# Patch tokens, a long convolution and a mixture of experts on one core: three more token blocks leave the shared stage and are worked as half chunks between the routed units

## The chip, the core and the metric

The kernel runs on one core of one Trainium2 chip. The metric is the device time of one launch in microseconds (us). A core has a matrix engine (TensorE, in the profile PE, with PEld for its weight loads), a vector engine (VectorE, DVE), a scalar engine (ScalarE, ACT), a general engine (GpSimd, POOL) that here also sends rows to places read from a list (scatter), and a queue of transfers (SyncE, SP). Each works off its own instructions in order, and they hand over by semaphores. On-chip memory has 128 partitions; the matrix engine writes to accumulation banks (PSUM) that VectorE and ScalarE read.

## The reference

64 images of 224x224 pixels are cut into 196 patches each, which with one class token gives 12,608 tokens of width 192. A long convolution is added; then comes the feed-forward part that this change is about.

```
probs = jax.nn.softmax(x @ router_w, axis=-1)
gates, idx = jax.lax.top_k(probs, TOPK_ROUTED)          # 2 of 8 experts
g = jax.nn.silu(jnp.einsum('bsd,edh->bseh', x, w_gate))  # h = 192
u = jnp.einsum('bsd,edh->bseh', x, w_up)
expert_out = jnp.einsum('bseh,ehd->bsed', g * u, w_down)
routed = jnp.einsum('bse,bsed->bsd', dense_g, expert_out)
shared = jax.nn.silu(x @ ws_gate) * (x @ ws_up) @ ws_down  # hidden 768
alpha = jax.nn.sigmoid(x @ sg_w + sg_b)
return alpha * shared + (1.0 - alpha) * routed
```

So each token goes through one shared expert of hidden width 768 and through the two of eight routed experts (hidden width 192) that a router picks for it. Here x is the normalised token row, and the result is added to the row.

## The kernel before

Work on tokens is cut into 25 **blocks** (`NBLK`) of 512 tokens (`BT`; four tiles of 128, the last block has three). The program runs through stages; this change touches the last three.

**The shared stage** (`shared_expert`) does two things at once. For every block it makes what the routed experts need ("routing"): VectorE adds the halves of the row (`add`, L1353), POOL makes the inverse deviation (`rstd`, L1284 to L1291, result `nb`), ACT normalises (`normal`, L1204) and rounds the high half to 16 bits (`x_high`, L1212), POOL makes the low half (`x_low`, L1296 and L1297), PE transposes (L1110), ACT copies the transposed rows to one of `XR` places (`x_out`, L1219 and L1223), PE makes the router's products (L1122), VectorE picks experts (`logits`), PE counts ranks (L1132), VectorE turns them into row addresses (`read_ranks` L1406 and `slots`, ending in L1442), and POOL scatters the rows to DRAM with two sends a tile, eight a block (`send`, L1308 and L1310). POOL's order in the body of block p is: two tiles of p sent, `rstd` of block p+2, one tile, `x_low` of p+2, the last tile.

Beside this, for the first `NOW` = 20 blocks, it works the shared expert in **chunks**: a chunk is one block and 128 of the 768 hidden columns, six to a block (`NSH`). A chunk is on PE `up` (ten products of 512 columns, L1145), on ACT `silu` (L1233) and `high` (L1239), on VectorE `hidden` (L1492) and `low` (L1497), then on PE `down` (twelve products of 192 columns, L1160); after a block's sixth, VectorE adds its output (`token_out`, L1504). PE runs `up` two chunks ahead of `down`.

How the two are woven is the list `PACE`: in period p (one per block) so many chunks are worked, and the routing steps stand at fixed chunks i of it. PE transposes block p+1 at i = 2, `normal` and `x_high` of p+1 stand on ACT at i = 0, the router at i = 3. `slots(p)` stands at chunk `turn(p)`: 1, or 2 behind a period of four chunks. `add` stands at the last but one chunk of a period. Before, `PACE` is 5, 5, 4 eight times and then 8, 120 chunks in all. In the last period, at i = 3, VectorE makes the table of units (L1454 to L1484); from it SP learns where to write eight transfers of filler rows (L1096), and the stage ends when all engines, and these, are done.

**The routed stage** (`routed_experts`) works **units**: 512 rows of one expert. With these inputs there are 52. Of them 48 (`STRAIGHT`) are written out, the rest are in a loop. In body i PE makes `up(i)` (15 products of 512 columns, L1652), then `down(i-1)` (20 products of 192, L1668); ACT makes two silus and two rounded copies (L1697 to L1705), VectorE two products and two differences (L1783 to L1791), then for unit i-1 the token numbers and gates (`meta`, L1754 to L1764) and half of the scaled output (`y_out`, L1772; ACT makes the other half, L1691). POOL sends unit i-1 with a small marking instruction (L1722) and four sends (L1726). There are two output buffers, so `down(i)` waits for both halves of `y_out(i-1)`, and POOL waits for both before it sends.

**The last stage** (`finish`) works the shared expert for the last `NLATE` = 5 blocks, 30 chunks, while POOL and VectorE add the routed parts to all rows and SP stores them.

The program is made of these functions:

## Time and profile before

| | us |
|---|---|
| median of 3 runs | 1275.32 (1271.84 to 1276.77) |
| the profiled execution's own time | 1265.87 |
| its span, first to last instruction | 1264.0 |
| shared stage (first up, last token_out) | 327.8 to 775.3 |
| routed stage (first up, last send's marking) | 780.7 to 1145.6 |
| last stage (first up, last product) | 1160.7 to 1258.6 |

All times of a row are read from the start of the span. In a row of the timeline the bracket says how long the engine had been idle before the instruction and what ended it. "issue" means that the profile shows nothing that was waited for, "remote" that the release came from outside what it can name. A matmul's start is measured, its length is a model; so products are priced here by the distance of their starts.

### The profile page before, as it was taken

What the parts mean: (1) busy time and instruction counts of PE and PEld (TensorE: products, weight loads), DVE (VectorE), ACT (ScalarE), POOL (GpSimd) and SP (SyncE); (2) the same over time, 40 slices, a digit from 0 to 9 for tenths busy, and PEclk for the clock granted to TensorE, in tenths of its full rate; (3) what the DMA queues carried; (4) which work ended last, traced back from release to release, by engine and by line L of the source; (5) the groups of instructions that cost most, each with busy time, mean ns of one, the idle gap of its engine ahead of it and who ended that gap; (6) DMA issues with size and microseconds to landing.
All of it is one profiled execution on the core that took longest, in us unless ns stands there. A gap on an engine that the chain in (4) does not pass through costs nothing. (4 is left out here: it accounts for less than half of the span.)

```text
span 1264.0 us, 24364 instructions
## 1 busy us (share of the span) xinstructions
PE 1044.1 (83%) x7867; PEld 719.3 (57%) x7868; DVE 867.9 (69%) x2637; ACT 537.2 (42%) x1023; POOL 648.7 (51%) x682
## 2 busy tenths in 40 slices
PE   5978997784699998999999996877778877773997
PEld 5867886683366655656666653444444444441555
DVE  6999776322487888978878763665665656651998
ACT  1234534222455565655555532444444444431332
POOL 0134412000377776777777760566666666643543
PEclk9988999787699999999999997999999899986999
DMA  8767786867994435443333126545545455333997
GB/s 295 241 231 262 238 261 157 208 137 172 200 210 137 118 92 133 135 116 96 99 102 93 52 81 175 121 102 127 121 98 126 105 118 126 87 77 105 308 305 239
DMA packets 285967, 196.08 MB, mean 155 GB/s; under 512 B 178840, under 2 KB 264602, under 8 KB 285590
## 3 DMA queue, kind: packets, MB, share of 16 engines
q1 hardware_dynamic: 251152, 142.46, 43.7%
q0 software_dynamic: 19488, 39.17, 9.1%
q10 hardware_dynamic: 15206, 12.93, 4.0%
q8 instruction: 66, 1.08, 0.4%
q14 instruction: 55, 0.45, 0.1%
HBM read 100.52 MB, written 74.65 MB: 139 GB/s over the span
## 5 line engine op out<-in xcount | busy, mean ns | idle before, releaser
L1726 POOL DMA_INDIRECT parts<-unit_yu,unit_token x208 | 217.5, 1046 | 69.9 <-issue 62.1
L1310 POOL DMA_INDIRECT routed<-rows_w,slot x198 | 215.8, 1090 | 65.6 <-issue 65.6
L1160 PE MATMUL pso<-ffn_w_hi,hh 128*128 128x192 f16 x480 | 119.3, 248 | 23.9 <-DVE hl L1497 17.6
L1492 DVE SCALAR_TENSOR_TENSOR hf<-psu,sg 128x512 f32<-128x512 f32 x120 | 82.9, 690 | 81.2 <-ACT sg L1233 39.6
L1233 ACT ACTIVATE sg<-psg 128x512 f32<-128x512 f32 x120 | 71.9, 599 | 142.8 <-PE psg L1145 96.0
L454 POOL TENSOR_TENSOR e_rs<-e_ve,mhalf 98x8 f32<-98x8 f32 x16 | 49.8, 3113 | 139.2 <-DVE e_ve L692 132.5
L1160 PE MATMUL pso<-ffn_w_hi,hl 128*128 128x192 f16 x480 | 119.0, 248 | 0.0
L1160 PE MATMUL pso<-ffn_w_lo,hh 128*128 128x192 f16 x480 | 119.0, 248 | 0.0
L1145 PE MATMUL psg<-xt,ffn_w_hi 128*128 128x512 f16 x360 | 118.5, 384 | 0.0
L1145 PE MATMUL psu<-xt,ffn_w_hi 128*128 128x512 f16 x360 | 117.9, 382 | 0.0
L1652 PE MATMUL u_gate<-unit_xtu,ffn_w_hi 128*128 128x512 f16 x156 | 55.6, 413 | 60.8 <-issue 35.1
L524 PE MATMUL ps<-w,area 128*98 128x192 f32 x528 | 100.6, 335 | 0.0
L402 ACT ACTIVATE u<-spare,e_nb,e_rs 98x192 f32<-98x192 f32 x124 | 56.1, 535 | 92.3 <-POOL e_nb L456 73.3
L1145 PE MATMUL psg<-xt,ffn_w_lo 128*128 128x512 f16 x240 | 92.1, 384 | 0.0
L1145 PE MATMUL psu<-xt,ffn_w_lo 128*128 128x512 f16 x240 | 91.7, 382 | 0.0
L1691 ACT ACTIVATE unit_yu<-u_out,unit_gates 128x192 f32<-128x192 f32 x104 | 38.1, 417 | 125.8 <-remote 78.3
L1497 DVE TENSOR_TENSOR hl<-hf,hh 128x512 f16<-128x512 f32 x120 | 90.7, 756 | 0.3 <-ACT hh L1239 0.3
L524 PEld LDWEIGHTS ps<-w,area 128*98 128x98 f32 x528 | 83.3, 169 | 5.3
L1783 DVE SCALAR_TENSOR_TENSOR unit_h<-u_up,stage 128x512 f32<-128x512 f32 x52 | 36.0, 692 | 60.9 <-remote 21.3
L1239 ACT CAST hh<-hf 128x512 f16<-128x512 f32 x120 | 73.7, 614 | 7.1 <-DVE hf L1492 4.9
L1921 POOL TENSOR_TENSOR end_part<-end_part 128x768 f32<-128x768 f32 (+1 forms) x25 | 47.4, 1899 | 55.8 <-DMA end_part<-parts 55.8
L1668 PE MATMUL u_out<-ffn_w_hi,unit_h0h 128*128 x208 | 51.8, 249 | 25.9 <-DVE unit_yu L1772 25.9
(245 smaller groups left out, 2806.9 us busy)
## 6 DMA issues: line engine op xcount, KB each, us to landing
end_part<-parts SPq DMA_DIRECT2D x48, 384.0 KB, 5.6
area<-in_xa_dram SPq DMA_DIRECT2D x33, 392.0 KB, 5.1
area<-in_xb_dram SPq DMA_DIRECT2D x33, 392.0 KB, 6.0
resid<-spare ACTq DMA_DIRECT2D x32, 294.0 KB
hin<-resid SPq DMA_DIRECT2D x24, 384.0 KB
yin<-mixed SPq DMA_DIRECT2D x96, 96.0 KB
spare<-in_xa_dram SPq DMA_DIRECT2D x15, 392.0 KB, 6.3
spare<-in_xb_dram SPq DMA_DIRECT2D x15, 392.0 KB, 7.4
```

Source lines behind the costliest of these rows:

```text
L402: last = nc.scalar.activation(u[0:HALF, n % 2, GI * g + n // 2], h[g % NH][:, n // 2, n % 2], ACT.Identity, bias=nb[g % NH][:, n], scale=r ...
L524: nc.tensor.matmul(out, xa[(C * g + c) % NSLOT][:, t], w32[:, c], start=(plain and c == 0 and k == 0), stop=False, skip_group_check=True)
L1145: last = nc.tensor.matmul(ps[:, m % 2], wt[:, k, cols], xt[b % XR][:, x], start=(a == 0), stop=(a == 4))
L1160: last = nc.tensor.matmul(o, hx[m % 2][:, ts], wd[k][:, m], start=(a == 0 and m == 0 and t % 2 == 0), stop=(a == 2 and m == NSH - 1), skip ...
L1233: nc.scalar.activation(sg[c % 2][:], psg[:, c % 2], ACT.Silu, scale=1.0 / SCALE).then_inc(s["sg_ready"], 1)
L1239: nc.scalar.copy(hh[c % 2][:], hf[c % 2][:]).then_inc(s["hh_ready"], 1)
L1310: nc.gpsimd.indirect_dma_start(out=routed[:, :], out_offset=bass.IndirectOffsetOnAxis(ap=slot[q][:, k, t:t + 1], axis=0), in_=rows_w[q][:, ...
L1492: nc.vector.scalar_tensor_tensor(out=hf[i][:], in0=psu[:, i], scalar=1.0 / SCALE, in1=sg[i][:], op0=ALU.mult, op1=ALU.mult).then_inc(s["hf ...
L1497: nc.vector.tensor_tensor(hl[c % 2][:], hf[c % 2][:], hh[c % 2][:], ALU.subtract).then_inc(s["hl_ready"], 1)
L1652: last = nc.tensor.matmul(ps[:], w[part][:, bass.ds(col + off, 128)], x[:, c], start=(m == 0), stop=(m == 4))
L1668: last = nc.tensor.matmul(o, h[q][:, k * 128:(k + 1) * 128], w[part][:, bass.ds(col + off, D)], start=(m == 0 and k % 2 == 0), stop=(m == ...
L1726: nc.gpsimd.indirect_dma_start(out=parts[:, :], out_offset=bass.IndirectOffsetOnAxis(ap=token[q][:, k:k + 1], axis=0), in_=y[q][:, k, :], ...
```

## The change

`NLATE` goes from 5 to 8, so the shared stage works 17 blocks, 102 chunks; it still routes all 25. `PACE` becomes four chunks in each of 24 periods and six in the last. `turn(p)` is then 2 in every period but the first.

Of the eight late blocks the first three (`HOSTED`) are worked in the routed stage, as **guests**: a guest is half of a chunk's tokens (256), 36 in all, each hosted by a unit i below 47 with i % 4 != 3. On PE a guest is ten products of 256 columns between `up(i)` and `down(i-1)`, and behind `down(i)` one body later, six products of 192. ACT gets a silu and a copy, VectorE a product (`hfx`), a difference (`hlx`) and, at every sixth guest, two output additions. The other five late blocks stay in the last stage, which keeps its 30 chunks; only its counts on the semaphores are shifted, since they are shared with the guests now.

Transposed rows get a ninth place (`XR` = 9), which lies in the tensor `area` behind the sums kept there; block 8 waits once for the stores out of `area`.

```
-NLATE = 5
+NLATE = 8
+HOSTED = 3
 NOW = NBLK - NLATE
-PACE = [5, 5, 4] * ((NBLK - 1) // 3) + [8]
-XR = 8
+LATE = NOW + HOSTED
+PACE = [4] * (NBLK - 1) + [6]
+XR = 9
...
+HALVES = 2 * HOSTED
+GUESTS = NSH * HALVES
+GUEST_OF = {i: n for n, i in enumerate([i for i in range(STRAIGHT - 1) if i % 4 != 3][:GUESTS])}
+HB = BT // 2
...
+                if b == XR - 1:
+                    act.wait_ge(s["area_out"], 64)
...
+            def guest_up(j):
+                b, half, m = guest_place(j)
+                cols, ts = slice(m * 128, (m + 1) * 128), slice(half * HB, (half + 1) * HB)
+                if j >= 2:
+                    pe.wait_ge(late["hf_ready"], j - 1)
+                for k in range(2):
+                    prods = ((wa[0], 0), (wa[1], 0), (wa[0], 2), (wb[0], 1), (wb[1], 1))
+                    for a, (wt, x) in enumerate(prods):
+                        last = nc.tensor.matmul(gps[:, j % 2, k * HB:(k + 1) * HB], wt[:, k, cols],
+                                                t["xt"][b % XR][:, x, ts], start=(a == 0), stop=(a == 4))
+                last.then_inc(late["g_ps"], 1)
+            def guest_down(j):
+                b, half, m = guest_place(j)
+                pe.wait_ge(late["hl_ready"], j + 1)
+                if m == 0 and j:
+                    pe.wait_ge(late["out_ready"], j // NSH)
+                for k in range(2):
+                    for a, (hx, r) in enumerate(((hhx, 0), (hhx, 1), (hlx, 0))):
+                        last = nc.tensor.matmul(gpo[:, k * D:(k + 1) * D], hx[j % 2][:, k * 128:(k + 1) * 128],
+                                                wd[r][:, m], start=(a == 0 and m == 0 and k == 0),
+                                                stop=(a == 2 and m == NSH - 1), skip_group_check=True)
+                last.then_inc(late["down_ps"], 1)
             def body(i, q, k, landed):
                 up(i, k, landed)
+                if guest(i) is not None:
+                    guest_up(guest(i))
                 if not (isinstance(i, int) and i == 0):
                     down(i - 1, 1 - q)
+                if isinstance(i, int) and guest(i - 1) is not None:
+                    guest_down(guest(i - 1))
...
+                j = guest(i)
+                if j is not None:
+                    act.wait_ge(late["g_ps"], j + 1)
+                    if j >= 2:
+                        act.wait_ge(late["hf_ready"], j - 1)
+                    nc.scalar.activation(sgx[j % 2], gps[:, j % 2, 0:HB], ACT.Silu,
+                                         scale=1.0 / SCALE).then_inc(late["sg_ready"], 1)
                 if not (isinstance(i, int) and i == 0):
                     y_out(i - 1, 1 - q)
+                if j is not None:
+                    act.wait_ge(late["hf_ready"], j + 1)
+                    if j >= 2:
+                        act.wait_ge(late["down_ps"], j - 1)
+                    nc.scalar.copy(hhx[j % 2][:], hfx[j % 2]).then_inc(late["hh_ready"], 1)
...
+                if isinstance(i, int) and guest(i - 2) is not None:
+                    guest_out(guest(i - 2))
+                j = guest(i)
+                if j is not None:
+                    dve.wait_ge(late["sg_ready"], j + 1)
+                    dve.wait_ge(late["g_ps"], j + 1)
+                    if j >= 2:
+                        dve.wait_ge(late["hl_ready"], j - 1)
+                    nc.vector.scalar_tensor_tensor(out=hfx[j % 2], in0=gps[:, j % 2, HB:2 * HB], scalar=1.0 / SCALE,
+                                                   in1=sgx[j % 2], op0=ALU.mult,
+                                                   op1=ALU.mult).then_inc(late["hf_ready"], 1)
                 if not (isinstance(i, int) and i == 0):
                     meta(i - 1, 1 - q)
                     y_out(i - 1, 1 - q)
+                if j is not None:
+                    dve.wait_ge(late["hh_ready"], j + 1)
+                    nc.vector.tensor_tensor(hlx[j % 2][:], hfx[j % 2], hhx[j % 2][:],
+                                            ALU.subtract).then_inc(late["hl_ready"], 1)
```

**ACT in the shared stage**, from the copy of a block's transposed rows (chunk 2 of a period, where `slots` now stands on VectorE as well) to the next block's `normal` (L1204, in the changed file L1214). Before, in a period of five chunks:

```order
L1219 COPY xt<-psx 128x1024
L1223 COPY xt<-psx 128x512
L1233 ACTIVATE sg<-psg 128x512
L1239 CAST hh<-hf 128x512
L1233 ACTIVATE sg<-psg 128x512
L1239 CAST hh<-hf 128x512
L1233 ACTIVATE sg<-psg 128x512
L1239 CAST hh<-hf 128x512
L1204 ACTIVATE xn<-area,nb,rs 128x192 x4
```

and now, in each period:

```order
L1231 COPY xt<-psx 128x1024
L1235 COPY xt<-psx 128x512
L1245 ACTIVATE sg<-psg 128x512
L1251 CAST hh<-hf 128x512
L1245 ACTIVATE sg<-psg 128x512
L1251 CAST hh<-hf 128x512
L1214 ACTIVATE xn<-area,nb,rs 128x192 x4
```

One chunk less lies between the place where the addresses of a block are made and the place where ACT asks for the inverse deviation that POOL makes behind that block's first four sends.

**VectorE in the routed stage**, one body from the first product of its unit (`unit_h0`). Before:

```order
L1783 SCALAR_TENSOR_TENSOR unit_h0_1<-u_up,stage0 128x512
L1786 SCALAR_TENSOR_TENSOR unit_h1_1<-u_short,stage0 64x512
L1789 TENSOR_TENSOR unit_h0l1<-unit_h0_1,unit_h0h1 128x512
L1791 TENSOR_TENSOR unit_h1s1<-unit_h1_1,unit_h1s1 64x512
L1754 SCALAR_TENSOR_TENSOR unit_shift<-unit_words,expert,unit_span 128x4
L1757 SCALAR_TENSOR_TENSOR unit_gate_part<-unit_words,expert 128x4
L1763 TENSOR_TENSOR unit_token0<-unit_shift,unit_words 128x4
L1764 TENSOR_TENSOR unit_gates0<-unit_gate_part,unit_words 128x4
L1772 TENSOR_SCALAR unit_yu0<-u_out,unit_gates0 128x192 x2
```

and now, in a body that hosts a guest:

```order
L1864 SCALAR_TENSOR_TENSOR unit_h0_1<-u_up,stage0 128x512
L1867 SCALAR_TENSOR_TENSOR unit_h1_1<-u_short,stage0 64x512
L1870 TENSOR_TENSOR unit_h0l1<-unit_h0_1,unit_h0h1 128x512
L1872 TENSOR_TENSOR unit_h1s1<-unit_h1_1,unit_h1s1 64x512
L1881 SCALAR_TENSOR_TENSOR stage1<-guest_up,stage1 128x256
L1822 SCALAR_TENSOR_TENSOR unit_shift<-unit_words,expert,unit_span 128x4
L1825 SCALAR_TENSOR_TENSOR unit_gate_part<-unit_words,expert 128x4
L1831 TENSOR_TENSOR unit_token0<-unit_shift,unit_words 128x4
L1832 TENSOR_TENSOR unit_gates0<-unit_gate_part,unit_words 128x4
L1840 TENSOR_SCALAR unit_yu0<-u_out,unit_gates0 128x192 x2
L1889 TENSOR_TENSOR unit_guest_hl0<-stage1,unit_guest_hh0 128x256
```

The guest's product, which reads what PE made for the guest, stands ahead of the token numbers, the gates and the scaled output of the unit before.

## Rows read from the trace of the kernel before

**Rows 1.** The page: the span.

```profile
span 1264.0 us, 24364 instructions
```

**Rows 2.** Stretches: length, busy PE, PEld, DVE, ACT, POOL, granted clock, DMA share, GB/s.

```profile
500.00:600.00 100.00, 94.21 (x799) 60.16 (x797) 83.26 (x327) 57.46 (x106) 76.60 (x82) 1.00 0.43 113
...
900.00:1000.00 100.00, 80.60 (x522) 47.43 (x520) 59.85 (x148) 44.06 (x87) 65.47 (x74) 0.95 0.52 116
```

**Rows 3.** Line L1442 (slots), all of it: durations, first and last start.

```profile
L1442 DVE CAST slot<-slotf x25: 171/172/269, 340.5 to 750.0; 128x8 uint32<-128x8 f32 x24, 128x6 uint32<-128x6 f32 x1
```

**Rows 4.** Timeline of VectorE: slots of blocks 12, 13, then of 15, 16.

```profile
547.79 0.17 DVE L1442 CAST slot<-slotf 128x8 uint32<-128x8 f32 x1
...
565.07 0.17 DVE L1442 CAST slot<-slotf 128x8 uint32<-128x8 f32 x1
...
599.99 0.17 DVE L1442 CAST slot<-slotf 128x8 uint32<-128x8 f32 x1
...
611.66 0.69 DVE L1492 SCALAR_TENSOR_TENSOR hf<-psu,sg 128x512 f32<-128x512 f32 x1
...
614.72 0.17 DVE L1442 CAST slot<-slotf 128x8 uint32<-128x8 f32 x1
```

**Rows 5.** Timeline of POOL over the same block.

```profile
600.25 0.19 POOL L1308 TENSOR_TENSOR carry<-eps 128x1 f32<-128x1 f32 x1 [0.41 <-DVE slot L1442]
...
605.13 0.97 POOL L1310 DMA_INDIRECT routed<-rows_w,slot  x1 [0.30 <-issue]
...
608.01 0.20 POOL L1291 TENSOR_TENSOR nb<-nm,rs 128x4 f32<-128x4 f32 x1
...
612.03 1.15 POOL L1297 TENSOR_TENSOR rows_w<-xn,rows_w 128x512 f16<-128x512 f32 x1
...
614.90 0.97 POOL L1310 DMA_INDIRECT routed<-rows_w,slot  x1 [0.30 <-issue]
```

**Rows 6.** Timeline of ACT over the same block.

```profile
608.24 1.86 ACT L1204 ACTIVATE xn<-area,nb,rs 128x192 f32<-128x192 f32 x4
...
610.88 0.59 ACT L1233 ACTIVATE sg<-psg 128x512 f32<-128x512 f32 x1
```

**Rows 7.** Timeline of PE: the last of an up, the first and last of a down.

```profile
769.84 0.38 PE L1145 MATMUL psu<-xt,ffn_w_lo 128*128 128x512 f16 x1
770.06 0.25 PE L1160 MATMUL pso<-ffn_w_hi,hh 128*128 128x192 f16 x1
...
770.97 0.25 PE L1160 MATMUL pso<-ffn_w_hi,hl 128*128 128x192 f16 x1
```

**Rows 8.** Timelines of SyncE and VectorE at the end of the shared stage.

```profile
758.09 11.32 SPq L1096 DMA_DIRECT2D routed<-stage  x8
...
773.91 1.39 DVE L1504 SCALAR_TENSOR_TENSOR area<-pso,alpha,area 128x192 f32<-128x192 f32 x4 [1.26 <-PE pso L1160]
```

**Rows 9.** The routed stage: POOL's marking line L1722, and POOL's waits for the output.

```profile
L1722 POOL TENSOR_TENSOR unit_carry<-unit_const x52: 189/191/231, 795.1 to 1145.6; 128x1 f32<-128x1 f32 x52
...
POOL unit_carry L1722 <- DVE unit_yu L1772: 75.5, 26, 18.5
```

**Rows 10.** Timeline of the routed stage over two units: PE, VectorE and POOL.

```profile
897.18 0.25 PE L1668 MATMUL u_out<-ffn_w_lo,unit_h1s 128*128 x1
...
900.72 0.15 DVE L1764 TENSOR_TENSOR unit_gates<-unit_gate_part,unit_words 128x4 f32<-128x4 f32 x1
...
902.62 0.74 DVE L1772 TENSOR_SCALAR unit_yu<-u_out,unit_gates 128x192 f32<-128x192 f32 x2 [1.74 <-remote]
...
903.60 0.19 POOL L1722 TENSOR_TENSOR unit_carry<-unit_const 128x1 f32<-128x1 f32 x1 [2.02 <-DVE unit_yu L1772]
...
905.61 1.31 POOL L1726 DMA_INDIRECT parts<-unit_yu,unit_token  x1 [0.30 <-issue]
...
913.99 0.97 POOL L1726 DMA_INDIRECT parts<-unit_yu,unit_token  x1 [0.30 <-issue]
...
916.22 0.74 DVE L1772 TENSOR_SCALAR unit_yu<-u_out,unit_gates 128x192 f32<-128x192 f32 x2 [2.72 <-remote]
```

More of the change, by code:

```diff
@@ L896, in feed_forward @@
              "pairs": ctx.enter_context(nc.sbuf_tensor("pairs", [128, 1], U32)),
[L897 removed]
+             "xt": [ctx.enter_context(nc.sbuf_tensor(f"xt{i}", [128, 3, BT], F16)) for i in range(XR - 1)]
+             + [area[:, AREA_SUMS:AREA_SUMS + 3 * BT // 2].bitcast(F16).rearrange("p (c n) -> p c n", c=3)],
              "alpha": [ctx.enter_context(nc.sbuf_tensor(f"alpha{i}", [128, NT], F32)) for i in range(XR)],
@@ L900, in feed_forward @@
              + [x[:, 0:HELD * D].rearrange("p (t d) -> p t d", d=D) for x in (spare, area)]}
+        late = {name: ctx.enter_context(nc.semaphore("e_" + name)) for name in
+                ("g_ps", "u_ps", "sg_ready", "hf_ready", "hh_ready", "hl_ready", "down_ps", "out_ready")}
         shared_expert(nc, io, t, spare, area, block_stored, y_stored, weights, resid, mixed, routed, out, consts)
-        routed_experts(nc, t, weights, routed, parts)
-        finish(nc, t, weights, parts, out)
+        routed_experts(nc, t, late, weights, routed, parts)
+        finish(nc, t, late, weights, parts, out)
 def tiles(b):
@@ L1558, in _, with routed_experts @@
             token_out(NOW - 1)
-def routed_experts(nc, t, weights, routed, parts):
+def routed_experts(nc, t, late, weights, routed, parts):
     with ExitStack() as ctx:
@@ L1590, in routed_experts @@
         pso = ctx.enter_context(nc.psum_tensor("u_out", [128, 2, 512], F32))
+        gps = ctx.enter_context(nc.psum_tensor("guest_up", [128, 2, 512], F32))
+        gpo = ctx.enter_context(nc.psum_tensor("guest_out", [128, 512], F32))
+        wa, wb, wd = shared_weights(t)
+        sgx = [weights["stage"][1][:, i * HB:(i + 1) * HB] for i in range(2)]
+        hfx = [weights["stage"][1][:, (2 + i) * HB:(3 + i) * HB] for i in range(2)]
+        hhx = [sb(f"guest_hh{i}", [128, HB], F16) for i in range(2)]
+        hlx = [sb(f"guest_hl{i}", [128, HB], F16) for i in range(2)]
         names = ("x_in0", "x_in1", "x_in2", "x_in3", "w_in0", "w_in1", "w_in2", "w_in3", "parts_ready", "meta", "g_ps", "u_ps", "c_ps", "sg0_ready",
@@ L1613, in table, with guest, guest_place @@
             return eng.value_load(t["units"][0:1, row, bass.ds(i, 1)], min_val=lo, max_val=hi)
+        def guest(i):
+            return GUEST_OF.get(i) if isinstance(i, int) else None
+        def guest_place(j):
+            half, m = divmod(j, NSH)
+            return NOW + half // 2, half % 2, m
         def wait(eng, name, value):
@@ L1774, in y_out, with guest_out @@
                 last.then_inc(s["y_d"], 1)
+            def guest_out(j):
+                b, half, m = guest_place(j)
+                if m < NSH - 1:
+                    return
+                dve.wait_ge(late["down_ps"], j + 1)
+                for k in range(2):
+                    at = 2 * half + k
+                    sums = sums_of(t, b, NT)[:, at]
+                    last = nc.vector.scalar_tensor_tensor(
+                        out=sums, in0=gpo[:, k * D:(k + 1) * D], scalar=t["alpha"][b % XR][:, at:at + 1], in1=sums,
+                        op0=ALU.mult, op1=ALU.add)
+                last.then_inc(late["out_ready"], 1)
             dve.sem_inc(s["begun"], 1)
@@ L1794, in body, with finish @@
                     y_out(i - 1, 1 - q)
+                if j is not None:
+                    dve.wait_ge(late["hh_ready"], j + 1)
+                    nc.vector.tensor_tensor(hlx[j % 2][:], hfx[j % 2], hhx[j % 2][:],
+                                            ALU.subtract).then_inc(late["hl_ready"], 1)
             schedule(n, dve, body)
+            for i in (STRAIGHT, STRAIGHT + 1):
+                if guest(i - 2) is not None:
+                    guest_out(guest(i - 2))
             meta(2 * n - 1, 1)
             y_out(2 * n - 1, 1)
-def finish(nc, t, weights, parts, out):
+def finish(nc, t, late, weights, parts, out):
     with ExitStack() as ctx:
@@ L1964, in _ @@
                 if c % NSH == 1 and c > NSH:
-                    token_out(NOW + c // NSH - 1)
+                    token_out(LATE + c // NSH - 1)
                 elif c >= 2:
```

35 lines of the change are left out of this document (18 added, 17 removed).

## The prediction

> **What bounds the kernel now.** I read the span, then the stretches of 100 us, then the timelines of the engines that wait for each other, at one place of each stage that the change touches. Every sum is made against the profiled execution's own 1265.87 us, whose span is 1264.0 [rows 1]; the median of the runs shown, 1275.32, lies 9.45 above it, and I add this at the end.
>
> In the shared stage PE is busy 94.21 us of 100 at granted clock 1.00, VectorE 83, POOL 77 [rows 2]. That looks like a stage bound by PE, and a reader would then price a chunk at its PE time. Its rhythm speaks against it. `slots` stands once a block, 25 times from 340.5 to 750.0 [rows 3]: 409.5 over 24 gaps, 17.06 a block. On PE a chunk is ten products of 512 columns at 0.22 and twelve of 192; 770.06 to 770.97 are eleven steps, 0.083 each [rows 7]. So it is 2.2 + 1.0 = 3.2 at the most, 3.1 without rounding. Yet a gap with five chunks is 17.28 (547.79 to 565.07) and one with four is 14.73 (599.99 to 614.72) [rows 4]: 2.55 apart, less than a chunk.  What ties the blocks together is a ring of handovers: `slots` at 599.99; POOL starts its sends at 600.25, ends the fourth at 605.13 + 0.97 = 606.10 and has `nb` at 608.21 [rows 5]; ACT starts `normal` at 608.24, and its next silu is at 610.88 [rows 6]; VectorE's `hidden` is at 611.66, and the next `slots` at 614.72 [rows 4]. PE has some work ahead in store, so it looks busy all along this ring. POOL itself needs 600.25 to 614.90 + 0.97, 15.6 us, for a block's round [rows 5].
>
> The routed stage is another matter: 52 units from 795.1 to 1145.6 [rows 9], 350.5 over 51, 6.87 a unit. PE's own work there is 15 x 0.22 + 20 x 0.083 = 5.0 a unit, and it is busy 80.60 us of 100 [rows 2]. POOL waited 75.5 us in 26 pauses for the scaled output [rows 9], of which 18.5 is the start; the rest is 2.3 each. They come once in two units. Rows 10 show the pair: `down`'s last product starts at 897.18, the token numbers and gates are ready at 900.87, but `y_out` starts at 902.62, after 1.74 us released from outside what the profile names, and 5.2 us after that product must have ended; POOL starts at 903.60 after 2.02 of waiting. The next such `y_out` is at 916.22, 13.60 later, after 2.72 of waiting, and 1.26 us after the last of eight sends has ended (913.99 + 0.97 = 914.96) [rows 10]. In other words, PE's message that an output is ready arrives late, about 1.2 us after POOL has ended a run of sends. I take it as a fact of the rows, whatever its mechanism is.
>
> **The shared stage.** 18 chunks leave it, 18 x 3.1 = 56 us of PE's time. By PE alone that would be the gain. By the ring it is much less. In the changed file every period has four chunks, but `slots` stands at chunk 2 of each, and `normal` at chunk 0 of the next. From `slots` to `normal` the ring takes 599.99 to 608.24, 8.25, set by POOL and not by chunks [rows 4 to 6]. From `normal` to the silu behind it is 2.64 [rows 6]. From the silu to `slots` is 614.72 - 610.88 = 3.84, with `slots` at chunk 1 [rows 4, 6]; now one more chunk lies between. On VectorE that is a product and a difference of 128x512, 2 x 0.69 = 1.4 [rows 4]. So 14.73 + 1.4 = 16.1, and the output additions (1.39 for six chunks [rows 8], two thirds of that a block, a part of it on the ring) bring 16.4. Bounds: POOL's round of 15.6 plus its handover, 15.7, and no gain at all but for rounding, 17.0. The first gap stays as it is. So 23 x (17.0 - 16.4) = 14 us, between 0 and 30.
>
> The last period loses two chunks, 6.2 us of PE. But SP's eight issues for the filler rows end at 758.09 + 11.32 = 769.41 and must then land, and VectorE ends at 773.91 + 1.39 = 775.30 [rows 8]. The issues hang on the table of units, which stays at chunk 3 of that period. So 5.9 is the most, and with an estimated 3 us for landing it is 2.7. The ninth place for rows costs nothing here: its one wait is for stores made long before; without that cover it would be one stall of ACT in one block, 1 or 2 us. Together the shared stage gives **-17**, between -3 and -33.
>
> **The routed stage.** A guest on PE is ten products of 256 columns, half of 0.22 each, and six of 192 at 0.083 [rows 7]: 1.6. A body with a guest is 5.0 + 1.6 = 6.6 of the 6.87 that a unit takes. It fits beside POOL's work, barely; with the granted clock at 0.95 [rows 2] nothing is left over. ACT's two steps are between half of 0.59 and the whole [rows 6], I take 0.39; VectorE's two are between half of 0.69 and the whole [rows 4], I take 0.42, nearer to the half since the elements are half. All of this is on engines with idle time in their stretches [rows 2] and costs nothing as an average. What costs is the order. Once PE's late message arrives, VectorE had only `y_out` to do (0.74 [rows 10]), its gates being ready since 900.87. Now the guest's product stands ahead of them. It needs the guest's own PE message, held back in the same way, then ACT's silu, 0.39; then the product, 0.42; then the four small operations for token numbers and gates, 4 x 0.15 [rows 10], and only then `y_out`: 1.4, with a handover 1.5, all on POOL's path. This strikes only where the hold meets a hosting unit. The holds come every second unit. In this trace they meet odd bodies; of the 36 guests 12 stand in odd ones and 24 in even ones. 12 x 1.5 = **+18**, and with about 2 us for the stretch's first and last guests and the output additions in the loop's tail, +20. Bounds: 0, if the messages of the guest come before the hold, and +36 if the rhythm shifts by one.
>
> Sends have two durations. The one at 905.61 took 1.31 and the one at 913.99 took 0.97 [rows 10]; the longer one lies beside VectorE's differences of two on-chip operands. A guest adds one such difference. If each lengthens one send by 0.34 on POOL's path, 36 x 0.34 = 12 us; I put it at zero in the sum, since the difference now stands behind `y_out`, where it often meets POOL's small operation instead, and I keep 12 as a bound.
>
> The Trainium skill, "SBUF — State Buffer", section "SBUF: two separate sides", says why this could be: a VectorE operation with two SBUF inputs takes the port pair that it shares with GpSimd for its whole length. It speaks against this change, and by it the +12 would be in the sum, 12 us more. The same page says that PE never waits for these ports, so it doesn't account for the late messages of PE; by that rule alone the holds would be something else and the 18 would rest on the rows only.
>
> **The last stage** has the same 30 chunks and the same instructions, 0.
>
> **The sum** is -17 + 20 + 0 = +3: 1268.9 on the profiled execution's own time, 1278 on the median's.
>
> **The rivals.** *First, the guests ride free.* POOL's sends set the stage and each guest's message comes ahead of the hold, because `guest_up` stands ahead of `down(i-1)` on PE. Then 0 in the routed stage and -17 to -30 in the shared one: 1245 to 1258, and 1255 as its value, near the -17. For it: VectorE and ACT idle 40 and 56 us of 100 [rows 2]. Against: in rows 10 the hold began with products that also stand before the end of `down`.
>
> *Second, slower: the hold meets an even, hosting body in every pair.* Price 1.5 each, 24 times, +36, hence 1275.3 - 17 + 36 = 1294. It decides once the guest's 1.6 us on PE has shifted the phase by one unit; what speaks for it is that odd and even are alike but for guests, and that the two pauses of rows 10 lie two units apart without anything in the code that fixes which.
>
> *Third, the routing ring doesn't shorten.* A gap of 17.0 instead of 16.4 gives -3 in the shared stage, so 1275.3 - 3 + 20 = 1292. For it: what this ring does under 24 equal periods is in no row, and 16.4 is built on one gap. Against: that gap, 14.73, would need 2.3 us more for one more chunk, and a chunk costs the ring 2.55 at the most [rows 4], with the output additions in it.
>
> *Fourth, the ports.* Each guest's difference lengthens a send, 12 on top of the forecast: 1290. The page named above is its rule.
>
> **How the numbers follow.** A measurement of this kernel can tell about 0.5% from no change, 6.4 us: 1269 to 1282 is "same". The forecast, in which the terms about cancel, has 0.38, with its own range of 1266 to 1288 (of this same 0.26, slower 0.08, faster 0.04). Guests free: 0.28, faster. The second: 0.19, the third: 0.09, the fourth: 0.06, all slower (0.01 of them falls back into same). Faster 0.32, same 0.27, slower 0.41. The range that leaves out a tenth on each side, the lowest of the first rival and the highest of the second, is 1252 to 1298.
>
> **What would show it.** Right: `slots` about 16.4 us apart and first to last 395 us; the stage's last token_out near 758; in the routed stage units 7.25 us apart while guests run, POOL's pauses longer by 1.5 in every second one, with VectorE's guest product and the four small operations between PE's message and `y_out`. Free: units still at 6.87 and pauses of 2.3. Second rival: 7.6 a unit, every pause long. Third: `slots` at 17.0. Fourth: more sends of 1.31 in each round, on top of those pauses. It would all be wrong if PE, at 6.6 of 6.87, becomes the one that sets the unit, or if POOL's round of 15.6 grows when `slots` moves.

## The result and the profile after

The changed kernel takes 1299.32 us (median of 4 runs, 1294.75 to 1309.28) against 1276.05 of the kernel before (4 runs): a ratio of 1.0194 with a 95% interval of 1.0124 to 1.0264. It is slower by 1.9%. The forecast was 1278, its range ended at 1298, and 1292 to 1294 stood in it as two slower rivals. The changed kernel's profiled execution took 1301.84, 36 us more than that of before (1265.87 [rows 1]). A part of this distance is probably that of two chips: the median of before in this comparison is 1276.05, ten above its profiled execution, and the runs below differ as much from chip to chip.

The page and the two stretches of 100 us, in the columns of [rows 2]:

```profile
span 1300.0 us, 24848 instructions
...
500.00:600.00 100.00, 86.95 (x716) 54.97 (x715) 78.51 (x300) 51.67 (x94) 70.23 (x79) 0.95 0.40 111
900.00:1000.00 100.00, 88.57 (x628) 57.32 (x628) 62.17 (x154) 47.01 (x99) 56.33 (x68) 0.95 0.48 102
```

In the shared stage PE is less busy than before (86.95 for 94.21), as it should be with fewer chunks; but VectorE and POOL, whose work a block didn't change, are less busy too (78.51 for 83.26, 70.23 for 76.60). The blocks therefore pass more slowly. The line of `slots` (L1442 before, L1454 now) says so directly, against [rows 3]:

```profile
L1454 DVE CAST slot<-slotf x25: 171/172/173, 339.3 to 761.4; 128x8 uint32<-128x8 f32 x24, 128x6 uint32<-128x6 f32 x1
```

422.1 us for 24 gaps, 17.59 a block, where before had 17.06 and the forecast 16.4 or 395 in all. The end of the stage follows it, as SyncE's and POOL's timelines show (to hold against [rows 8]):

```profile
769.56 11.29 SPq L1106 DMA_DIRECT2D routed<-stage  x8
...
785.02 0.10 POOL L1799 MEMSET unit_const<- 128x1 f32 x1 [14.87 <-POOLq L940]
```

SyncE's issues of the filler rows end at 780.85, 19.5 behind the last `slots` (before: 769.41, 19.4 behind it). The second row is the first instruction of the routed stage, at 776.38 before and at 785.02 now.

In the routed stage the 52 units run from 804.5 to 1184.1, 7.44 us a unit for 6.87 [rows 9]:

```profile
L1790 POOL TENSOR_TENSOR unit_carry<-unit_const x52: 189/190/500, 804.5 to 1184.1; 128x1 f32<-128x1 f32 x52
```

POOL's waits there, from 800 to 1185 (us in total, times, longest):

```profile
POOL unit_carry L1790 <- DVE unit_yu L1840: 88.9, 33, 19.4
POOL parts L1794 <- issue: 67.2, 192, 2.3
POOL parts L1794 <- remote: 24.9, 13, 2.3
```

The pauses for the scaled output are 33 in place of 26, but not longer: (88.9 - 19.4) / 32 = 2.17 each, where before had 2.3. And there is a new kind, 24.9 us in 13 waits inside the rounds of four sends. The code shows what is waited for: a unit's second, third and fourth send hold until PE has made the first, second and third group of products of the unit after next.

So the 36 us are: the routed stage's first marking 9.4 later (804.5 for 795.1), 29 more for its units (379.6 for 350.5), and 2.5 less behind it.

### The profile page after: what moved, and what is told of

Read it like the earlier page. It is cut to its first block and busy times, and to the rows that moved or that the text cites. A ratio compares the mean times of both kernels' runs of the same rounds, so it can differ in the third digit from the quotient of the medians.

```text
span 1300.0 us, 24848 instructions
## 1 busy us (share of the span) xinstructions
PE 1062.8 (82%) x8047; PEld 742.7 (57%) x8048; DVE 884.6 (68%) x2673; ACT 543.5 (42%) x1059; POOL 646.0 (50%) x682
## 5 line engine op out<-in xcount | busy, mean ns | idle before, releaser
L1170 PE MATMUL pso<-ffn_w_hi,hh 128*128 128x192 f16 x408 | 103.5, 254 | 49.7 <-DVE hl L1509 31.8
L1504 DVE SCALAR_TENSOR_TENSOR hf<-psu,sg 128x512 f32<-128x512 f32 x102 | 70.3, 689 | 86.5 <-ACT sg L1245 67.7
L1170 PE MATMUL pso<-ffn_w_hi,hl 128*128 128x192 f16 x408 | 103.4, 253 | 0.0
L1170 PE MATMUL pso<-ffn_w_lo,hh 128*128 128x192 f16 x408 | 103.3, 253 | 0.0
L1155 PE MATMUL psg<-xt,ffn_w_hi 128*128 128x512 f16 x288 | 98.7, 398 | 0.0
L1155 PE MATMUL psu<-xt,ffn_w_hi 128*128 128x512 f16 x288 | 95.0, 385 | 0.0
L1170 PEld LDWEIGHTS pso<-ffn_w_hi,hh 128*128 128x128 f16 x408 | 40.7, 100 | 71.1 <-DVE hl L1509 57.3
L1155 PE MATMUL psg<-xt,ffn_w_lo 128*128 128x512 f16 x192 | 76.2, 397 | 0.0
L1155 PE MATMUL psu<-xt,ffn_w_lo 128*128 128x512 f16 x192 | 73.4, 383 | 0.0
L1509 DVE TENSOR_TENSOR hl<-hf,hh 128x512 f16<-128x512 f32 x102 | 71.4, 700 | 1.5 <-ACT hh L1251 1.5
```

The lines of the kernel that those rows point to most:

```text
L1155: last = nc.tensor.matmul(ps[:, m % 2], wt[:, k, cols], xt[b % XR][:, x], start=(a == 0), stop=(a == 4))
L1170: last = nc.tensor.matmul(o, hx[m % 2][:, ts], wd[k][:, m], start=(a == 0 and m == 0 and t % 2 == 0), stop=(a == 2 and m == NSH - 1), skip ...
L1504: nc.vector.scalar_tensor_tensor(out=hf[i][:], in0=psu[:, i], scalar=1.0 / SCALE, in1=sg[i][:], op0=ALU.mult, op1=ALU.mult).then_inc(s["hf ...
L1509: nc.vector.tensor_tensor(hl[c % 2][:], hf[c % 2][:], hh[c % 2][:], ALU.subtract).then_inc(s["hl_ready"], 1)
```

## Experiments

Each run is told with its edit to the changed file, unless another is named. Four chips were used, and every run stands beside the kernel before on its own chip: s1, s2, r1 and r5 on the first (before: 1279.13), b0, b2, c1 and r2 on the second (1265.94), r3, r4 and c2 on the third (1259.54), and the last set of four on the fourth (1263.95, and 1266.28 in its own profile). Which chip the first pair of profiles was taken on is not on record, so a difference from 1299.32 or 7.44 is one between chips that may differ.

### The shared stage: what the ring is made of

**s1_logits_early** moves VectorE's expert choice ahead of its collision with POOL.

```
-                    if i == 0 and p and PACE[p - 1] == 4:
-                        logits(p, p % 2, tiles(p))
...
-                    if i == 4 and r < NBLK:
+                    if i == min(n - 1, 4) and r < NBLK:
                         logits(r, r % 2, tiles(r))
```

> The changed kernel with VectorE's expert choice (logits) of a block at the end of chunk 3 of the period before instead of in chunk 0 of its own period. Theory of the collision: in the changed kernel the choice's small operations start as POOL's x_low starts, one of them takes 2.15 us in place of 0.19, and the wait lies on the ring from x_high to slots. Out of POOL's way the choice ends before x_low, slots come every 16.2 us in place of 17.6, and the kernel is 30 us faster (22 to 40). Rival, that the output additions and PE's late messages set the ring and the collision has cover: slots stay at 17.3 to 17.6 and the time within 8 us.

What made me suspect the collision is this pair of timelines of the changed kernel, VectorE's choice (L1408 is its last step) and POOL's `x_low` (L1308, L1309):

```profile
669.14 2.15 DVE L1408 TENSOR_TENSOR oh<-hot 128x32 f16<-128x32 f32 x1
671.21 0.68 DVE L1504 SCALAR_TENSOR_TENSOR hf<-psu,sg 128x512 f32<-128x512 f32 x1
```

```profile
669.43 0.69 POOL L1308 TENSOR_TENSOR rows_w<-xn,rows_w 128x256 f16<-128x256 f32 x1
670.06 1.17 POOL L1309 TENSOR_TENSOR rows_w<-xn,rows_w 128x512 f16<-128x512 f32 x1
```

The small step lasts until POOL's second operation is over: 2.15 us, while the shortest of its kind is 0.19. In the changed kernel 11 of 24 last over 1 us, in before one. After the edit VectorE's timeline reads:

```profile
659.97 0.19 DVE L1408 TENSOR_TENSOR oh<-hot 128x32 f16<-128x32 f32 x1
...
664.31 1.62 DVE L1509 TENSOR_TENSOR hl<-hf,hh 128x512 f16<-128x512 f32 x1
...
668.65 0.17 DVE L1454 CAST slot<-slotf 128x8 uint32<-128x8 f32 x1
```

and POOL's, beside the second of these rows:

```profile
664.21 1.17 POOL L1309 TENSOR_TENSOR rows_w<-xn,rows_w 128x512 f16<-128x512 f32 x1
```

The step is short everywhere, but `slots` runs from 336.9 to 755.3, 17.43 a block, and the time is 1289.91 (ratio to before 1.0104, 1.0051 to 1.0157; before here 1279.13). The rival was right on the spacing, 17.3 to 17.6 by its words (on the time, 8 us by its words, only 9.4 between chips can be given): `x_low` now stretches the chunk's difference, 1.62 in place of 0.68. The collision has moved and not gone. Eight later profiles (r1, r5, r2, r3, r4 and the last set but before) have the changed kernel's shared stage untouched, and they size the gain. Over the last 23 gaps they and the first profile have means from 17.19 to 17.49, 17.32 in the middle, where s1 has 17.14; on s1's own chip it is 17.31 (r1) and 17.43 (r5). So the collision on the small step is worth 0.2 to 0.3 a block there, and even this is lost again in the first gap, 24.2 in s1 and 20.1 in r1 and r5: the routed stage's first marking is at 797.0 in s1 and at 797.3 in r1. The 30 us of my theory did not come; a gain in time is not shown.

**s2_early_turn1** makes `slots` stand at chunk 1 again, too:

```
-            return 2 if p and PACE[p - 1] == 4 else 1
+            return 1
```

> As s1_logits_early, and slots one chunk earlier as well (chunk 1 of each period, as before the change). Theory of the ring: one chunk less between normal and slots takes another 0.5 to 1.4 us off the block, until POOL's own round of about 15.6 sets it: slots every 15.7, 10 us faster than s1_logits_early. Rival, that POOL's round sets it already in s1: no difference between the two.

```profile
L1454 DVE CAST slot<-slotf x25: 170/172/174, 341.8 to 721.7; 128x8 uint32<-128x8 f32 x24, 128x6 uint32<-128x6 f32 x1
```

15.83 a block, and 1260.48 us: 0.9859 of before (0.9815 to 0.9903), and 29 below s1 on the same chip, three times what I expected. Over 23 gaps it is 15.74, 1.40 under s1. One chunk between `normal` and `slots` costs the ring 1.4 us net, the figure that the prediction worked out from two operations of 0.69. The agreement is in part luck. Between `nb` and the next `slots`, where the chunk lies, s1 takes 9.17 and s2 6.97, 2.20 less; between `slots` and `nb` s2 takes 8.63 and s1 7.90, 0.73 more (means of 22 blocks). This one place of `slots` is worth more than all of the shared stage's loss: before has 17.06, the changed kernel 17.59, s2 15.83. The granted clock is not held equal: from 360 to 720 it is 0.96 in s1 and 0.99 in s2. c1 below has 0.97 there and the same spacing of 15.76, so the clock is hardly the cause.

**b2_before_early_turn1** makes both edits in the kernel before.

> The kernel before with the two edits of s2_early_turn1: the expert choice at the end of periods of four as well, and slots at chunk 1 of every period. If the ring of handovers set the shared stage of before, as the prediction says, its blocks shrink from 17.06 to 16.0 or less and the kernel gains 15 to 25 us. Rival: with 4.9 chunks a block PE's own work, 4.9 x 3.1 + 1.5 = 16.7, already set it, and the edits gain under 6 us.

```profile
L1442 DVE CAST slot<-slotf x25: 170/171/341, 338.7 to 741.1; 128x8 uint32<-128x8 f32 x24, 128x6 uint32<-128x6 f32 x1
```

16.77 a block for 17.07 on the same chip, 1257.6 us for 1265.94, ratio 0.9939 (0.9913 to 0.9965). That lies between the two expectations, nearer to the rival, by which PE's own work set the block: 4.9 x 3.1 + 1.5 = 16.7, where the 1.5 for the routing products is my estimate. I read from it that ring and PE stood almost level before. The prediction's "its rhythm speaks against it" was then only half true of before, and true of the changed kernel, where the same estimate gives 4 x 3.1 + 1.5 = 13.9.

### The routed stage: order, work, or chip

**r1_guest_behind** moves the guest's product on VectorE behind the unit's gates and output:

```
+                if not (isinstance(i, int) and i == 0):
+                    meta(i - 1, 1 - q)
+                    y_out(i - 1, 1 - q)
                 j = guest(i)
                 if j is not None:
                     dve.wait_ge(late["sg_ready"], j + 1)
...
-                if not (isinstance(i, int) and i == 0):
-                    meta(i - 1, 1 - q)
-                    y_out(i - 1, 1 - q)
```

> The changed kernel with the guest's product on VectorE behind the token numbers, gates and scaled output of the unit before. The theory on record (order on VectorE puts 1.5 us on POOL's path in hosting bodies): the routed stage falls back by 12 to 18 us. Rival, that PE's longer body and POOL's waits for PE's messages set it: the 13 waits inside POOL's rounds (24.9 us) stay, and the stage changes by less than 6 us.

1283.63 us, 1.0036 of before (1.0006 to 1.0067), where the changed kernel has 1.0194. The waits inside POOL's rounds are 10.7 us where the changed kernel's profile has 24.9. So order seems to set the other kind of wait as well. But s1 and s2 are of the same chip and have the guests in the change's own order. POOL's marking line in s1, s2 and r1:

```profile
L1788 POOL TENSOR_TENSOR unit_carry<-unit_const x52: 189/190/498, 797.0 to 1168.3; 128x1 f32<-128x1 f32 x52
```

```profile
L1788 POOL TENSOR_TENSOR unit_carry<-unit_const x52: 189/190/497, 767.2 to 1146.6; 128x1 f32<-128x1 f32 x52
```

```profile
L1790 POOL TENSOR_TENSOR unit_carry<-unit_const x52: 189/191/231, 797.3 to 1165.8; 128x1 f32<-128x1 f32 x52
```

Their 51 units take 371.3, 379.4 and 368.5. On this chip the order is thus worth 3 to 11 us, below the 12 to 18 that I expected; s1's and r1's whole times, 1289.91 and 1283.63 with shared stages of one length, are 6 apart.

**r5_no_guests** leaves out all guest work:

```
+GUEST_OF, GUESTS, HALVES = {}, 0, 0
```

> The changed kernel without any guest work: the shared expert of three blocks is left out altogether. The routed stage of the changed kernel should then be that of before, 6.87 us a unit, and no send should wait for PE in its round; the shared stage stays at 17.6 a block. If the stage stays at 7.4 instead, something other than guests made it longer. The whole time would be 1265 to 1270.

```profile
L1791 POOL TENSOR_TENSOR unit_carry<-unit_const x52: 187/188/232, 802.7 to 1169.7; 128x1 f32<-128x1 f32 x52
...
820.00:1100.00 280.00, 223.88 (x1377) 128.98 (x1374) 159.99 (x389) 119.31 (x233) 169.20 (x196) 0.90 0.50 109
```

This was a surprise: 1289.2 us and 7.20 a unit, without a single guest, where before has 6.87. The granted clock of 820 to 1100 was 0.90: it fell to half for 3.4 or 6.8 us about every 20, 58 of the 280 us in all. Taken at its word, over half of the routed loss had nothing to do with guests.

**b0_before_again** was the kernel before on another chip than this one.

> The kernel before, profiled a second time. The run without guests had a routed stage of 7.19 us a unit where the first profile of before has 6.79 (units 0 to 47), with TensorE's granted clock at half in 80 of 340 us against 37. If that rhythm is this run's own, a second profile of before shows about 7.0 to 7.2 too and a time of 1275 to 1280; if 6.79 belongs to the kernel before, it comes again and something of the changed kernel other than the guests' work made the stage longer.

1266.17, units from 794.1 to 1145.1, 6.88. The 6.8 to 6.9 do belong to before, at least on that chip; its runs lay at 1266 there and at 1279 on the chip of r1 and r5. That called for one set on one chip.

**b0b_before_third, a0_after_again, r5b_no_guests_again, r1b_behind_again** are before, the changed kernel, r5 and r1 once more, all on one chip.

> The kernel before once more, for comparison on one chip with the three that follow. Chips differ: the runs of before lay at 1279 on one and at 1266 and 1260 on two others. Expected here: units of 6.8 to 7.1 (0 to 47).

> The changed kernel again, beside before on the same chip. If the guests and their order make the routed stage long, its units are 0.5 to 0.7 above those of before here as well; if the first profiles came from unlike chips, the difference is 0.3 or less. Shared stage 17.5 a block.

> The changed kernel without guest work again, beside before on the same chip. If 7.19 a unit was its chip's, the unit here equals that of before within 0.1; if it is 0.3 above before again, something outside the guests (the stage's own rhythm after another start) is part of the 36 us.

> The changed kernel with the guest's product behind the scaled output, again. If the order is what costs, its unit is 0.3 to 0.5 below that of the changed kernel on this chip and at most 0.1 above the kernel without guests.

POOL's marking line of the four, in that order, and a stretch of 280 us from the last of them and from the changed kernel:

```profile
L1722 POOL TENSOR_TENSOR unit_carry<-unit_const x52: 187/189/665, 794.2 to 1144.7; 128x1 f32<-128x1 f32 x52
```

```profile
L1790 POOL TENSOR_TENSOR unit_carry<-unit_const x52: 187/188/502, 802.5 to 1172.8; 128x1 f32<-128x1 f32 x52
...
820.00:1100.00 280.00, 252.29 (x1800) 164.92 (x1801) 183.75 (x453) 137.86 (x289) 163.87 (x192) 0.96 0.48 107
```

```profile
L1791 POOL TENSOR_TENSOR unit_carry<-unit_const x52: 189/191/230, 798.0 to 1147.4; 128x1 f32<-128x1 f32 x52
```

```profile
L1790 POOL TENSOR_TENSOR unit_carry<-unit_const x52: 187/188/231, 800.2 to 1152.1; 128x1 f32<-128x1 f32 x52
...
820.00:1100.00 280.00, 254.74 (x1915) 171.56 (x1914) 193.30 (x477) 150.57 (x308) 182.53 (x204) 1.00 0.50 113
```

| | a unit | 51 units | whole |
|---|---|---|---|
| before | 6.87 | 350.5 | 1266.28 |
| changed | 7.26 | 370.3 | 1290.53 |
| no guests | 6.85 | 349.4 | 1264.20 |
| guest's product behind | 6.90 | 351.9 | 1270.04 |

On this chip guests cost 20.9 us in all (370.3 - 349.4). Their order costs 18.4 of it (370.3 - 351.9), and their work 2.5. Without guests the stage is that of before. The changed kernel's units are 0.39 above those of before, between the two values that I had written down. Each figure is of one execution. POOL's pauses agree with it: waits for the output but for the first, and waits inside its rounds, are together 58.5 us in before, 59.9 without guests, 84.0 in the changed kernel and 55.8 with the guest's product behind. The granted clock is 0.96 in the changed kernel and 1.00 in r1b; whether it is a part of the price of the order or follows from the longer pauses isn't separated.

The 18.4 is not the price everywhere: on the chip of r1 the same move of the product gave 3 to 11 us, and all guest work 4 to 12 (s1 and s2 against r5's 367.0). The 7.20 of r5 is not repeated (6.85 here), so chips, or the rhythm that a run falls into on them, can differ by 0.35 a unit, 18 us, which is as much as the change itself. The clock goes with it, at half for 58 of the 280 us there and for 14 here. Why that one chip is slower stays open.

**r3_few_products** and **r4_small_ops** each cut one half of the guests' work, in the place where the change put it: the products on PE from 16 to 4, or ACT's and VectorE's operations to 8 columns of 256.

```
-                    for a, (wt, x) in enumerate(prods):
+                    for a, (wt, x) in enumerate(prods[:1]):
...
-                    for a, (hx, r) in enumerate(((hhx, 0), (hhx, 1), (hlx, 0))):
+                    for a, (hx, r) in enumerate(((hhx, 0), (hlx, 0))[k:k + 1]):
```

```
-                    nc.scalar.activation(sgx[j % 2], gps[:, j % 2, 0:HB], ACT.Silu,
+                    nc.scalar.activation(sgx[j % 2][:, 0:8], gps[:, j % 2, 0:8], ACT.Silu,
...
```

> The changed kernel with the guests' products on PE cut from 16 to 4 (two of 256 columns, two of 192); the guests' work on ACT and VectorE stays, and so does its order. The shared expert's output of three blocks is incomplete. If PE's longer body makes the routed stage long, a unit falls from 7.48 to about 7.2, the value without guests; if the order on VectorE does, it stays at 7.4 or more, since the guest's product still stands ahead of the scaled output.

> The changed kernel with the guests' silu, copy, product and difference on ACT and VectorE cut to 8 of 256 columns; all products on PE stay, and so do the waits. The guests' rows are not computed. If the length of these operations is the price, a unit falls from 7.48 to 7.2; if it is the wait for PE's guest message that stands ahead of the scaled output, or PE's longer body, it stays at 7.4 or more.

7.13 and 7.09 a unit (801.4 to 1165.1 and 800.4 to 1161.9), 1284.61 and 1279.06, with before at 1259.54 on their chip. Each is some 0.3 above the 6.81 of a kernel without guests there (c2, below), so neither cut alone takes the cost away. By what was written down before, though, both came out on the side of the work: a fall to 7.2 was to mean PE's longer body or the length of the small operations, and 7.4 the order. The changed kernel itself was not run on that chip, so the two runs neither confirm the order nor share the cost out.

**r2_no_pace_waits** takes out the waits inside POOL's rounds:

```
-                    if k and isinstance(i, int):
-                        pool.wait_ge(s[("g_ps", "u_ps", "c_ps")[k - 1]], i + 3)
```

> The changed kernel without the waits by which POOL's second to fourth send of a unit hold for PE's products of two units later. They cost 24.9 us in 13 places in the changed kernel and 2.9 in before. If they are what the guests lengthened, POOL's rounds run through and the routed stage falls by 10 to 20 us. Rival: they keep POOL from running ahead of PE, whose messages come late beside sends, and the same time comes back as waits for the scaled output: within 6 us, or longer.

```profile
POOL unit_carry L1790 <- DVE unit_yu L1838: 134.3, 35, 18.8
```

1320.89 us, 1.044 of before (1.0388 to 1.0492): 7.95 a unit. The rival was right and more: these 24.9 us are not a cost to remove, since more than the same time comes back as waits for the output, 115.5 us in 34 pauses behind the first, 3.4 each. My reading, which no run separates, is the rival's: the waits hold POOL back until PE's messages are out, and without them POOL sends on and the messages come later still.

### A kernel that is faster than both

**c1_turn1_behind** is s2 and r1 together: all of the change, with `slots` at chunk 1, the expert choice one chunk earlier, and the guest's product behind the output.

> The changed kernel with s2_early_turn1 and r1_guest_behind together. If their gains lie in different stages and add, 1299 - 39 - 16 = 1244; if the routed stage only changes its rhythm from run to run, 1255 to 1260. Slots at 15.8, units at 7.2.

```profile
L1454 DVE CAST slot<-slotf x25: 170/171/173, 337.3 to 718.6; 128x8 uint32<-128x8 f32 x24, 128x6 uint32<-128x6 f32 x1
...
L1788 POOL TENSOR_TENSOR unit_carry<-unit_const x52: 187/190/229, 762.1 to 1113.4; 128x1 f32<-128x1 f32 x52
```

1232.69 us against 1265.94 of before on the same chip: 0.9762 (0.9714 to 0.9809). 15.89 a block and 6.89 a unit. I had expected 1244, or 1255 to 1260, and units at 7.2; it came out better than both. The idea of the change holds: with the guests in it a unit takes what it takes in before on that chip, 6.88.

**c2_turn1_no_guests** is c1 without guest work.

> The kernel c1_turn1_behind without any guest work (the shared expert of three blocks is left out). In c1 a unit takes 6.93. If guests behind the scaled output ride free, this one takes 6.9 as well, and the whole time stays within 5 us of 1232; if they still cost something, it is under 6.8.

1235.92 on another chip, units from 768.1 to 1115.5, 6.81. c1's 6.89 is 0.08 above it, 4 us, with the chips' own difference in it, between the two values written down. With the 2.5 and 1.5 us of the pairs on one chip (r1b against r5b, r1 against r5), guests behind the output ride nearly free.

## Why the prediction was wrong

**The shared stage is the step that failed.** -17 was forecast, +8.6 came (the stage's end at 785.02 for 776.38), outside the step's own bounds of -3 and -33. The ring of handovers that it named does set the changed kernel, since moving one step of it moves every block (s1 against s2). What was mis-sized is the start of the sum, 14.73 [rows 4], and in it the way from `nb` to the next `slots`. `slots` to `nb` was forecast as 8.2 and is 7.9 on average. From `nb` on, the one gap has 6.5, to which the forecast added 1.4 and 0.3, so 8.2; the changed kernel takes 9.5 (mean of 22 blocks). 14.73 is the shortest of seven gaps of four chunks in the trace of before; their mean is 15.74 (15.8, 15.8, 16.2, 17.3, 14.7, 15.1, 15.2), and s2 shows 15.74 too. With 1.40 for the moved `slots` this gives 17.14, which is s1, and the changed kernel's shared stage lies 0.05 to 0.35 above it in nine profiles. The 0.3 that I had added for output additions stood for something that a mean over blocks already holds.

**A misread row hid this.** The prediction took 17.28 (547.79 to 565.07) for a gap of five chunks and set it against the 14.73 of one with four. Between these two `slots` stand four products of a chunk:

```profile
549.21 0.69 DVE L1492 SCALAR_TENSOR_TENSOR hf<-psu,sg 128x512 f32<-128x512 f32 x1 [1.25 <-ACT sg L1233]
555.12 0.69 DVE L1492 SCALAR_TENSOR_TENSOR hf<-psu,sg 128x512 f32<-128x512 f32 x1 [1.90 <-ACT sg L1233]
558.43 0.69 DVE L1492 SCALAR_TENSOR_TENSOR hf<-psu,sg 128x512 f32<-128x512 f32 x1
562.51 0.68 DVE L1492 SCALAR_TENSOR_TENSOR hf<-psu,sg 128x512 f32<-128x512 f32 x1
```

Block 12 follows a period of four chunks, so its `slots` stands at chunk 2 and the next at chunk 1 of five: four lie between. Both gaps are of one kind. The 2.55 between them is no price of a chunk but the scatter within a kind, and "a chunk costs the ring 2.55 at the most", the argument against the third rival, falls with it. The upper bound, "no gain at all but for rounding, 17.0", was no bound at all: it took today's block, which had 4.9 chunks and `slots` at chunk 1 or 2, for the worst of a ring with `slots` always at 2.

The end of that stage gave back the 2.7 that was worked out: the last `slots` is 11.4 later and the stage's end 8.6. The limit is the one named, SyncE's issues. The 3 us for landing had no row behind them; the next stage starts 4.2 behind the issues' end (780.85 to 785.02). Before, it started 1.1 behind VectorE's last addition (775.30 to 776.38), which the sum left out, and the two about cancel.

**The routed stage was right in size on one chip, in part by luck.** +20 was forecast. In the last set the units take 19.8 more, and 18.4 of it is the order on VectorE, forecast at 18. The first pair of profiles shows 29, and on the chip of r1 the order is worth only 3 to 11. The way it comes about was only half foreseen. Pauses of 2.3 us did not grow by 1.5, they have 2.2; there are more of them, and the delay also reaches POOL through PE: with y_out late, `down` and then the next unit's products are late, and sends wait for these. The timelines of the changed kernel, PE first, then VectorE and POOL, show one such place:

```profile
904.75 0.38 PE L1680 MATMUL u_up<-unit_xtu,ffn_w_lo 128*128 128x512 f16 x1
```

```profile
910.27 0.69 DVE L1864 SCALAR_TENSOR_TENSOR unit_h<-u_up,stage 128x512 f32<-128x512 f32 x1 [4.83 <-remote]
...
913.16 0.74 DVE L1852 SCALAR_TENSOR_TENSOR area<-guest_out,alpha,area 128x192 f32<-128x192 f32 x2
913.82 0.41 DVE L1881 SCALAR_TENSOR_TENSOR stage<-guest_up,stage 128x256 f32<-128x256 f32 x1
914.15 0.21 DVE L1822 SCALAR_TENSOR_TENSOR unit_shift<-unit_words,expert,unit_span 128x4 f32<-128x4 f32 x1
...
914.91 0.74 DVE L1840 TENSOR_SCALAR unit_yu<-u_out,unit_gates 128x192 f32<-128x192 f32 x2
```

```profile
907.71 0.98 POOL L1794 DMA_INDIRECT parts<-unit_yu,unit_token  x1 [0.30 <-issue]
910.90 0.97 POOL L1794 DMA_INDIRECT parts<-unit_yu,unit_token  x1 [2.21 <-remote]
912.18 1.07 POOL L1794 DMA_INDIRECT parts<-unit_yu,unit_token  x1 [0.30 <-issue]
915.89 0.19 POOL L1790 TENSOR_TENSOR unit_carry<-unit_const 128x1 f32<-128x1 f32 x1 [2.63 <-DVE unit_yu L1840]
```

The last product of the unit's `u_up` starts at 904.75, but VectorE gets PE's message at 910.27, 1.6 behind the end of a run of sends (907.71 + 0.98 = 908.69); POOL's held send goes at 910.90. This is the late message of the prediction again. Then the unit's own four operations come, and behind them the guest's output addition and product stand ahead of the scaled output, 0.66 and 0.33 us by their starts; POOL waits until 915.89. The prediction said nothing of the waits inside a round, though the code has them and [rows 9] is the view that lists them.

**The ports.** They were put at zero in the sum, with 12 as a bound, and their sign was more sends of 1.31. The changed kernel has fewer: 11 of 208 sends last over 1.2 us in the last set, 38 in before and 36 in r1b. A round without a pause over 0.8 us, from one marking to the next, takes 5.75 us in the changed kernel, 5.87 in before and 6.07 in r1b. A send beside the unit's differences lasts 1.40 in r1b:

```profile
907.12 0.69 DVE L1872 TENSOR_TENSOR unit_h1s<-unit_h,unit_h1s 64x512 f16<-64x512 f32 x1
```

```profile
907.26 1.40 POOL L1794 DMA_INDIRECT parts<-unit_yu,unit_token  x1 [0.30 <-issue]
908.96 0.97 POOL L1794 DMA_INDIRECT parts<-unit_yu,unit_token  x1 [0.30 <-issue]
```

So a longer send is there, but not from the guests in the changed kernel. In r1b the four sends of a unit take 4.28 us for 4.16 in before, 0.12 more, 6 us over all units if none of it had cover; all guest work cost 2.5 there. The Trainium skill, "SBUF — State Buffer", section "SBUF: two separate sides", tells of an exclusive lock on a port pair between GpSimd and a VectorE operation with two SBUF inputs, against a GpSimd operation that reads SBUF: whichever starts first keeps it for the whole instruction, and the other waits. The 2.15 us of a 0.19 us step beside `x_low` agree with a wait of this kind, and there it is VectorE that waits; its order is not shown, since the step's recorded start, 669.14, is ahead of POOL's, 669.43.

**The last stage** was forecast at 0, and what lies behind the last marking took 2.5 us less in the first pair and 3.9 less in the last set. No run looks at why.

**The chances.** 0.41 stood on slower, 0.09 on "the routing ring doesn't shorten", priced at 1292, and it is the ring that failed to shorten. The measured 1299 is beyond it, since the ring became longer; the rival's price was capped by the same false bound, and its chance kept low by the misread gap. The second rival, 1294 with 7.6 a unit and every pause long, came near in the time only: pauses of 2.2 are not its sign.

## To carry to other kernels

Where stages hand over in a ring, count the steps of other work between two of its members and price each move of a member by that work: here one chunk was 1.4 us a block and decided the sign of the change. Before two gaps are compared, count in the trace what lies between their ends. Take the ring's present length as a mean over all blocks of the kind, never from one, and don't take today's mean for an upper bound when every block gets the arrangement that only some had. Work fitted into another engine's slack belongs behind whatever the bottleneck waits for; the same 36 half chunks cost 21 us ahead of it and 2.5 behind on one chip, 4 to 12 and 1.5 on another.

## What was not expected of the hardware

A wait that paces an engine can be worth more than it costs: taking 24.9 us of waits out of POOL's rounds gave 405.6 us for 51 units, where the changed kernel has 379.6 in one profile and 370.3 in another, on other chips. PE's messages come late while POOL sends: products that started at 904.75 were known to VectorE at 910.27, 1.6 behind the last send's end, and in before the distance is 1.3 (914.96 to 916.22); the mechanism stays open. The runs of before lay at about 1279 us on one chip and 1266 and 1260 on two others, and the same kernel without guests took 7.20 us a unit on the first and 6.85 on a fourth, with granted clocks of 0.90 and 0.98; here a difference of 1% between profiles is evidence only when they are of one chip. A VectorE step of 0.19 us lasted 2.15 beside POOL's two differences; in 11 of 24 blocks it lasted over 1 us.
